# A fused decoder layer: where the third stage's weights lie, when they are loaded, and two steps inside the stage

### What does this kernel compute?

```python
x = x + attn(ln(x))                    # stage 1: 16 heads of 16, causal
x = x + xattn(ln(x), ctx_1024)         # stage 2: 16 heads of 64, 512 + 1024 keys
x = x + ffn(ln(x))                     # stage 3 (first half) and the experts

def mha(x, Wqkv, bqkv, Wo, bo):        # in ffn: attention over 4 batches, per position
    q, k, v = split(x @ Wqkv.T + bqkv, 3)
    scores = einsum("bhqd,bhkd->bhqk", q, k) / sqrt(64)
    o = einsum("bhqk,bhkd->bhqd", softmax(scores), v)
    return o @ Wo.T + bo
y = layer_norm(x + mha(x), g1, be1)
z = layer_norm(y + moe(y), g2, be2)    # argmax(y @ Wg.T) picks one of 8 experts
```

### What does the change do?

The third stage's weight and row buffers are allocated behind a pad of 2944 floats per partition, so that they lie above the second stage's buffers. Their loads are issued at the start of stage 2, ahead of those of the first pair; g2, be2 and the routing constants stay after stage 2 and are counted by another semaphore. On ScalarE, `exp_c(0)` stands ahead of `qkv_out(1)`. The bias of v is no longer added by TensorE with `ones_r` and `bq_r`, but as the per-partition bias of the copy of the turned attention output, `oT_c` (the weights of a softmax add up to one).

```diff
--- before.py
+++ after.py
@@ -45,6 +45,7 @@
 FT = DF // P
 
 
+PAD_C = 2944
 MT = (B * S + E * (P - 1)) // P
 STEPS = MT - 1
 assert MT % 2 == 1
@@ -168,15 +169,7 @@
         route_c = sb("route_c", [P, NT + E * E + MT])
         lane = sb("lane", [P, 1])
         ctx_c = ExitStack()
-        wqkv_c = sb("wqkv_c", [P, KT, 3 * D], ctx=ctx_c)
-        wo_c = sb("wo_c", [P, KT, D], ctx=ctx_c)
-        wg_c = sb("wg_c", [P, KT, E], ctx=ctx_c)
-        bqkv = sb("bqkv", [P, 3 * D], ctx=ctx_c)
-        bo_c = sb("bo_c", [P, D], ctx=ctx_c)
-        g1 = sb("g1", [P, D], ctx=ctx_c)
-        be1 = sb("be1", [P, D], ctx=ctx_c)
-        rank = sb("rank", [P, E], ctx=ctx_c)
-        bq_r = sb("bq_r", [64, 3 * D], F32R, ctx=ctx_c)
+        bq_r = sb("bq_r", [64, 2 * D], F32R, ctx=ctx_c)
         ones_r = sb("ones_r", [64, P], F32R, ctx=ctx_c)
         stats_c = sb("stats_c", [P, 2, B, 6], ctx=ctx_c)
         mv_c = sb("mv_c", [P, 2 * TPB, B, 2], ctx=ctx_c)
@@ -196,6 +189,16 @@
         lgm = sb("lgm", [P, NT], ctx=ctx_c)
         lge = sb("lge", [P, NT, E], ctx=ctx_c)
         lgi = sb("lgi", [P, NT], ctx=ctx_c)
+        above_b = sb("above_b", [P, PAD_C], ctx=ctx_c)
+        wqkv_c = sb("wqkv_c", [P, KT, 3 * D], ctx=ctx_c)
+        wo_c = sb("wo_c", [P, KT, D], ctx=ctx_c)
+        wg_c = sb("wg_c", [P, KT, E], ctx=ctx_c)
+        bqk = sb("bqk", [P, 2 * D], ctx=ctx_c)
+        bv_c = sb("bv_c", [P, KT], ctx=ctx_c)
+        bo_c = sb("bo_c", [P, D], ctx=ctx_c)
+        g1 = sb("g1", [P, D], ctx=ctx_c)
+        be1 = sb("be1", [P, D], ctx=ctx_c)
+        rank = sb("rank", [P, E], ctx=ctx_c)
         ctx_c.close()
 
         x1 = sb("x1", [P, 2, X1_LEN])
@@ -398,6 +401,12 @@
                 sp.dma_start(lng[:, :], io["ln_g"]).then_inc(load_b, 16)
                 sp.dma_start(lnb[:, :], io["ln_b"]).then_inc(load_b, 16)
                 sp.dma_start(bo_b[:, :], row(io["b_bo"], D)).then_inc(load_b, 16)
+                for dst, src in ((wqkv_c, "c_wqkv"), (wo_c, "c_wo"), (wg_c, "c_wg")):
+                    sp.dma_start(dst[:, :, :], io[src].rearrange("(k p) n -> p k n", p=P)).then_inc(load_c, 16)
+                for dst, src, n in ((bqk, "c_bqk", 2 * D), (bo_c, "c_bo", D), (g1, "c_g1", D), (be1, "c_be1", D),
+                                    (rank, "rank", E)):
+                    sp.dma_start(dst[:, :], row(io[src], n)).then_inc(load_c, 16)
+                sp.dma_start(bv_c[:, :], io["c_bv"]).then_inc(load_c, 16)
                 with sp.Fori(0, B * PAIRS) as i:
                     b = sp.snap(i // PAIRS)
                     hp = sp.snap(i % PAIRS)
@@ -418,11 +427,8 @@
                 sp.wait_ge(zero_set, 1 + 1)
                 sp.dma_start(sorted_y.rearrange("(j p) d -> p j d", p=P),
                              zeros[:, :].unsqueeze(1).broadcast_to([P, MT, D])).then_inc(zeroed, 16)
-                for dst, src in ((wqkv_c, "c_wqkv"), (wo_c, "c_wo"), (wg_c, "c_wg")):
-                    sp.dma_start(dst[:, :, :], io[src].rearrange("(k p) n -> p k n", p=P)).then_inc(load_c, 16)
-                for dst, src, n in ((bqkv, "c_bqkv", 3 * D), (bo_c, "c_bo", D), (g1, "c_g1", D), (be1, "c_be1", D),
-                                    (g2, "c_g2", D), (be2, "c_be2", D), (rank, "rank", E)):
-                    sp.dma_start(dst[:, :], row(io[src], n)).then_inc(load_c, 16)
+                for dst, src, n in ((g2, "c_g2", D), (be2, "c_be2", D)):
+                    sp.dma_start(dst[:, :], row(io[src], n)).then_inc(load_e, 16)
                 sp.dma_start(route_c[:, :], row(io["route"], NT + E * E + MT)).then_inc(load_e, 16)
                 for dst, src in ((lane, "lane"), (before, "before"), (ones, "ones")):
                     sp.dma_start(dst[:, :], io[src]).then_inc(load_e, 16)
@@ -792,7 +798,7 @@
                 def oT_c_out(p):
                     for k in range(KT):
                         a.wait_ge(c_otr, p * KT + k + 1)
-                        a.activation(oT_c[:, k, :], ps[:, 6 + k, :], ACT.Copy).then_inc(c_oT, 1)
+                        a.activation(oT_c[:, k, :], ps[:, 6 + k, :], ACT.Identity, bias=bv_c[:, k:k + 1]).then_inc(c_oT, 1)
 
                 def yT_out(p):
                     for k in range(KT):
@@ -802,12 +808,13 @@
                     a.activation(lg[:, :, :].rearrange("p (s q) e -> p q s e", s=B)[:, p, :, :],
                                  ps[:, 6, 0:B * E].rearrange("p (s e) -> p s e", e=E), ACT.Copy).then_inc(c_lg_out, 1)
 
+                a.wait_ge(load_c, 16 * 9)
                 uT_out(0)
                 qkv_out(0)
                 uT_out(1)
+                exp_c(0)
                 qkv_out(1)
                 uT_out(2)
-                exp_c(0)
                 oT_c_out(0)
                 exp_c(1)
                 qkv_out(2)
@@ -1055,11 +1062,11 @@
                 dve_pair(B * PAIRS - 1, B - 1, False)
             end_stage(v, 2)
             if last_stage >= 3:
-                v.wait_ge(load_c, 160)
+                v.wait_ge(load_c, 16 * 9)
                 v.wait_ge(c_setup, 2)
-                v.tensor_copy(bq_r[0:1, :], bqkv[0:1, :]).then_inc(c_setup, 1)
+                v.tensor_copy(bq_r[0:1, :], bqk[0:1, :]).then_inc(c_setup, 1)
                 v.wait_ge(c_setup, 3)
-                v.tensor_tensor(bq_r[32:33, :], bqkv[32:33, :], cast(bq_r[0:1, :]), ALU.subtract).then_inc(c_setup, 1)
+                v.tensor_tensor(bq_r[32:33, :], bqk[32:33, :], cast(bq_r[0:1, :]), ALU.subtract).then_inc(c_setup, 1)
                 v.tensor_copy(ones_r[:, :], cast(ones_r[:, :])).then_inc(c_setup, 1)
                 tiles = lambda ap: ap[:, :, :].rearrange("p (s q) d -> p q s d", s=B)
 
@@ -1208,7 +1215,7 @@
                     .then_inc(c_arg, 1)
             end_stage(v, 3)
             if last_stage >= 3:
-                v.wait_ge(load_e, 16 * 4)
+                v.wait_ge(load_e, 16 * 6)
                 v.wait_ge(r_ps, 1 + 1)
                 v.wait_ge(c_arg, 6)
 
@@ -1539,7 +1546,7 @@
                 pe_pair(B * PAIRS - 1, False)
             end_stage(pe, 2)
             if last_stage >= 3:
-                pe.wait_ge(load_c, 160)
+                pe.wait_ge(load_c, 16 * 9)
                 pe.wait_ge(c_setup, 5)
 
                 def turn_u(n):
@@ -1566,10 +1573,9 @@
                         half = slice((t % 2) * D, (t % 2 + 1) * D)
                         if n > 0 and t % 2 == 0:
                             pe.wait_ge(c_qkv, (n - 1) * 6 + B + t // 2 + 1)
-                        pe.matmul(ps[:, 4 + t // 2, half], ones_r[:, :], bq_r[:, 2 * D:3 * D], start=True, stop=False)
                         for k in range(KT):
                             last = pe.matmul(ps[:, 4 + t // 2, half], uT[:, k, t * P:(t + 1) * P], wqkv_c[:, k, 2 * D:3 * D],
-                                             start=False, stop=k == KT - 1)
+                                             start=k == 0, stop=k == KT - 1)
                         if t % 2:
                             last.then_inc(c_qkv_ps, 1)
 
@@ -1627,7 +1633,7 @@
             end_stage(pe, 3)
             if last_stage >= 3:
 
-                pe.wait_ge(load_e, 16 * 4)
+                pe.wait_ge(load_e, 16 * 6)
                 pe.wait_ge(c_arg, 6)
                 pe.matmul(ps[:, 0, 0:NT * E], before[:, :], emask[:, :, :].rearrange("p t e -> p (t e)"),
                           start=True, stop=False)
@@ -1717,7 +1723,7 @@
         "b_wq": a["L0_xattn_Wq"], "b_wk": a["L0_xattn_Wkv"][:, :inner], "b_wv": a["L0_xattn_Wkv"][:, inner:],
         "b_wm": a["L0_xattn_Wm"], "b_wo": a["L0_xattn_Wo"],
         "c_wqkv": a["L0_ffn_Wqkv"].T, "c_wo": a["L0_ffn_Wo"].T, "c_wg": a["L0_ffn_Wg"].T,
-        "c_bqkv": a["L0_ffn_bqkv"], "c_bo": a["L0_ffn_bo"],
+        "c_bqk": a["L0_ffn_bqkv"][:2 * D], "c_bv": a["L0_ffn_bqkv"][2 * D:].reshape(KT, P).T, "c_bo": a["L0_ffn_bo"],
         "c_g1": a["L0_ffn_g1"], "c_be1": a["L0_ffn_be1"], "c_g2": a["L0_ffn_g2"], "c_be2": a["L0_ffn_be2"],
         "rank": np.arange(E, dtype=np.float32),
         "route": np.concatenate([np.arange(NT) * P, np.tril(np.ones((E, E)), -1).ravel(), np.arange(MT)]).astype(np.float32),
```

### What does the profiler show before the change?

The page is one execution under the profiler, slowest core; times in us unless marked ns, Lnnn a source line. Parts: engine busy times, 40 slices in busy tenths (PEclk is TensorE's granted clock), DMA queues, the critical chain, the costliest instruction groups (busy, mean ns, idle before and its releaser), DMA issues.

```text
span 2651.5 us, 34984 instructions
## 1 busy us (share of the span) xinstructions
PE 2153.5 (81%) x11262; PEld 1421.7 (54%) x11262; DVE 1491.6 (56%) x2194; ACT 1278.0 (48%) x2324; POOL 733.9 (28%) x763
## 2 busy tenths in 40 slices
PE   4437777748999999999999999999999966846891
PEld 2225565625655655656656556556556543546881
DVE  4877767645646646556556556466466537930115
ACT  1236666615655655655656556556556531202220
POOL 1223434331322312312312213213223122323223
PEclk8659999969999999999999999999999987858996
DMA  1000000001101001001001001011010020006882
GB/s 54 0 0 0 0 0 0 0 28 32 44 26 47 30 26 51 26 26 51 26 26 51 26 26 51 26 34 43 26 50 27 26 72 11 0 30 248 305 291 87
DMA packets 75130, 127.51 MB, mean 48 GB/s; under 512 B 7521, under 2 KB 59361, under 8 KB 69217
## 3 DMA queue, kind: packets, MB, share of 16 engines
q1 hardware_dynamic: 66944, 71.65, 8.6%
q0 software_dynamic: 8160, 55.54, 6.0%
HBM read 116.95 MB, written 10.22 MB: 48 GB/s over the span
## 4 chain that ended last, share of the span: by engine, by line
PE 53%; DVE 18%; issue 12%; ACT 9%; DMA 3%; POOL 2%; SPq 1%; DVEq 1%; POOLq 0%; ACTq 0%
PE ps L1469 13%; PE ps L1442 11%; PE ps L1417 9%; PE ps L1520 5%; ACT prob_a L668 3%; PE ps L1666 3%; ACT q_dup L738 3%; DVE q_dup L1015 3%; DMA ys<-sorted_y 2%; DVE k_st L1025 2%; DVE nmax L992 2%; PE ps L1529 2%; DVE nmax_a L933 2%; PE ps L1380 2%; PE ps L1361 2%
## 5 line engine op out<-in xcount | busy, mean ns | idle before, releaser
L521 POOL TENSOR_SCALAR prob<-prob,rinv 128x1536 f32<-128x1536 f32 x256 | 396.6, 1549 | 1169.3 <-DVE rinv L997 1169.3
L1442 PE MATMUL ps<-k_st,q_dup 128*128 128x512 f32 x1536 | 465.9, 422 | 62.9 <-DVE k_st L1025 51.8
L719 ACT ACTIVATE prob<-ps,nmax 128x1536 f32<-128x1536 f32 x256 | 394.8, 1542 | 205.1 <-DVE nmax L992 205.1
L992 DVE TENSOR_REDUCE nmax<-ps 128x1 f32<-128x1536 f32 x256 | 448.1, 1750 | 74.4 <-PE ps L1442 58.4
L1469 PEld LDWEIGHTS ps<-ident,prob 128*128 128x128 f32 x3072 | 362.1, 141 | 188.7 <-issue 100.5
L1469 PE MATMUL ps<-ident,prob 128*128 128x128 f32 x3072 | 445.2, 277 | 10.2 <-ACT probT L730 8.1
L730 ACT ACTIVATE probT<-ps 128x512 f32<-128x512 f32 x512 | 288.5, 595 | 316.3 <-PE ps L1469 316.3
L1520 PE MATMUL ps<-probT,v_b 128*64 128x512 f32 x1536 | 343.7, 596 | 0.3 <-DVE probT L1007 0.3
L1007 DVE COPY probT<-ps 128x512 f32<-128x512 f32 x256 | 177.1, 692 | 280.5 <-PE ps L1469 280.5
L1442 PEld LDWEIGHTS ps<-k_st,q_dup 128*128 128x128 f32 x1536 | 261.2, 190 | 136.6 <-DVE k_st L1025 69.2
L1015 DVE SCALAR_TENSOR_TENSOR q_dup<-ps,q_dup 64x512 fp32r<-64x512 f32 x128 | 88.2, 689 | 245.5 <-ACT q_dup L738 242.5
(11 more groups left out here) (211 smaller groups left out, 2878.8 us busy)
## 6 DMA issues: line engine op xcount, KB each, us to landing
memT<-in_ctxT SPq DMA_DIRECT2D x32, 1024.0 KB, 5.5
wq_s<-in_b_wq SPq DMA_DIRECT2D x32, 128.0 KB, 2.2
wk_s<-in_b_wk SPq DMA_DIRECT2D x32, 128.0 KB, 2.3
wm_s<-in_b_wm SPq DMA_DIRECT2D x32, 128.0 KB, 2.5
wv_s<-in_b_wv SPq DMA_DIRECT2D x32, 128.0 KB, 5.3
wo_s<-in_b_wo SPq DMA_DIRECT2D x32, 128.0 KB, 2.1
sorted_y<-zeros SPq DMA_DIRECT2D x1, 2944.0 KB, 11.1
ys<-sorted_y SPq DMA_DIRECT2D x23, 128.0 KB, 2.9
```

The costliest lines, as they stand in the source:

```text
L521: g.tensor_scalar(prob[:, u % NPROB, :], prob[:, u % NPROB, :], rinv[:, u:u + 1], 1.0, ALU.mult, ALU.mult)\
L719: a.activation(prob[:, u % NPROB, :], ps[:, 3 * (u % 2):3 * (u % 2) + 3, :], ACT.Exp, bias=nmax[:, u:u + 1], accum_out=rsum[:, u:u + 1]).t ...
L992: v.tensor_reduce(nmax[:, u:u + 1], ps[:, 3 * (u % 2):3 * (u % 2) + 3, :] .rearrange("p a n -> p (a n)"), AX, ALU.max, negate=True).then_i ...
L1442: last = pe.matmul(ps[:, 3 * (u % 2) + c, :], q_dup[:, h, part, qt * P:(qt + 1) * P], k_st2[:, h, c * 512:(c + 1) * 512], start=part == 0, ...
```

### How fast was the old version?

| what | value |
|---|---|
| time, median of 3 runs | 2660.48 us (2657.99 to 2666.28) |
| the profiled execution's own time | 2653.42 us |
| its span | 2651.5 us |
| mean granted TensorE clock | 0.921 |
| busy: PE, DVE, ACT, POOL | 81%, 56%, 48%, 28% |
| chain that ended last: PE, DVE, "issue", ACT, DMA | 53%, 18%, 12%, 9%, 3% |

### Did it help?

New time over old: 0.987, so faster.

The changed kernel took 2627.2 us (median of 4 runs, 2617.42 to 2631.93) against 2659.23 us before: the ratio is 0.987, 95% interval 0.9836 to 0.9904, which is 32 us less. Measured once more on another occasion it was 2625.31 against 2657.43 us, ratio 0.988 (0.9847 to 0.9912).

What follows compares the result with a forecast made beforehand. The prediction took the kernel around the change to be bound by one chain through a hand-over. Its terms, 18.5 + 12.4 + 1.3 + 2.8 = 35.0 us off 2660.5, gave 2625.5 us, range 2617 to 2634.

Steps and rivals of the forecast that it cites:

- The main cause: Hand-over from stage 2 to stage 3: with the weights already there, the statistics start near 2174.3, 18.5 us less.
- I count nothing: Start of stage 2: moved loads, 17.7 us as a block, cost nothing because the layer norms come before the pair's weights.
- The exponentials: Part 0 of stage 3: moved ahead of part 1's copies, they bring its weighing and projection about 12.4 us earlier.
- only those of part 2 count, 1.3 us: Stage 3: of the removed bias products only part 2's save time, 1.3 us; those of parts 0 and 1 fall into the former wait.
- with a shorter pause most of that goes: TensorE's first products of stage 3, at half clock after nearly 28 us waiting: 2.8 us saved, bias products beside them included.
- strongest way to slower: Loads delay stage 2's layer-norm row, repaying 17.7 us; exponentials delay part 1's copies; code loading shows 5 us or more: 2666 us; slower 0.02.

### Why the prediction came out, and where it did not

The time of 2625.5 us that was forecast stands against 2627.2 and 2625.31 us measured. Three of its steps still missed, and the number is near in part by luck: the exponentials gave more than was put down for them, while the bias products, the clock and the stage before gave less or took something back.

Some words for what follows. The statistics are VectorE's first work on the layer norm of stage 3. The first score product is VectorE's first multiplication of queries with keys. A residual sum is VectorE's addition of a part's output projection, which TensorE has left in PSUM; there are four, one for each part.

**The main cause, right.** The gain is a wait of VectorE, and all engines behind it, for ten transfers that were issued only once stage 2 was over. The prediction put the statistics 18.5 us earlier. They start 2.2 us behind the last sum of stage 2 instead of 21.2, which is 19.0 us. With the loads alone put back behind stage 2 the statistics start at 19.2 us and the time to the first routing product is 170.3 us instead of 152.6 and 151.7. So 16.9 us of the hand-over come from fetching early and 2.1 us from two rows fewer and a shorter one to wait for. The Trainium skill, "DMA: Bandwidth & Descriptors", section "Rules for kernel authors", says to issue a transfer early and wait on its semaphore late; this case's trace agrees, with those 16.9 us.

**No price in stage 2, wrong step: "I count nothing".** The forecast was that the moved loads have room because the layer norms come first. But the layer norms themselves wait for a row, `bo_b`, which is issued just ahead of the moved loads. It lands 4.4 to 5.3 us after its issue in the five traces with early loads, and 3.0 to 3.1 us in the three without. GpSimd holds up the first layer norm until a counter shows this row and two others landed, though in the trace after it reads `bo_b` itself only from 576.6 us on, 24.8 us after the landing. The delay goes through the layer norms to TensorE's first products with a pair's weights:

| kernel | third stage's loads | from the start of stage 2 to those products | the 16 products | stage 2 |
|---|---|---|---|---|
| before | late | 39.6 | 9.6 | 1624.1 |
| before, exponentials moved up alone | late | 39.6 | 9.5 | 1623.7 |
| changed, loads alone put back | late | 39.6 | 9.5 | 1623.8 |
| changed | early | 41.0 | 8.5 | 1624.1 |
| changed, second trace | early | 41.1 | 10.2 | 1625.7 |
| changed, exponentials alone put back | early | 41.0 | 8.9 | 1624.4 |
| changed, bias of v put back on TensorE | early | 41.8 | 9.8 | 1626.2 |
| changed, TensorE kept busy in its pauses | early | 41.6 | 9.9 | 1626.3 |

All numbers are in us. Behind these products the rest of stage 2 takes 1574.4 to 1574.9 us in all eight traces, so the delay of 1.4 to 2.2 us is kept to the end. Only the 16 products themselves, quick in two traces, hide it there. On average stage 2 is 1.5 us longer with the early loads.

**The exponentials, right, and larger than the 12.4 us forecast.** Moved alone in the kernel before, they shorten the time from the end of stage 2 to the first routing product from 185.6 to 171.1 us, 14.5 us, and the time of the kernel from 2655.72 to 2642.15 us. 12.8 us of it come ahead of the first residual sum. Another 2.8 us come between the first two sums, where VectorE was busy 27.4 of 30.6 us before and is 27.3 of 27.8 us now: TensorE had been the later engine there, and is no more. About 1 us is lost again between the last two sums.

**The bias of v, a step that was not borne out: "only those of part 2 count, 1.3 us".** That is what the bias products taken off TensorE were to be worth beside the early exponentials. The 2.8 us between the first two sums, which the 1.3 us were to be a part of, come with the exponentials alone, with every bias product still in place. Behind the first score product the kernel with the bias products and early exponentials takes 128.95 us, the changed kernel 130.61 and 128.91. With the loads late in both, it is 128.95 us with the products and 130.91 without. On top of the early exponentials the removal of the products thus has no gain from there on that these traces could show; only 0.6 us of a shorter set-up is plain. In the one trace of the changed kernel with the products put back, the step between the first two sums is 1.5 us longer, which would be the 1.3 us; TensorE's projection had run slowly there, 5.41 us, where it took 3.72 in the kernel with the same products and a step of 27.79 us. In the old order it would have counted: there the products held the copies ahead of the exponentials, and since they also slowed their neighbours a part's v products took 5.56 us with them and 3.62 without. With the exponentials alone put back in the changed kernel VectorE's wait for them is 8.4 us, where it was 12.5 with the products, and that kernel's time to the first routing product is only 7.4 to 8.3 us longer, not 12: the two moves save in part the same wait.

**TensorE's clock, wrong step: "with a shorter pause most of that goes", 2.8 us.** Between the statistics and the first score product the kernel before needs 20.8 us, the changed one 19.8 and 20.6, so the term is 1.0 or 0.2 us. TensorE's pause shrank from 28 to 9 us, and the clock still fell in it. The granted clock and busy time of the changed kernel around that point (columns: from:to, length, busy us and count of PE, PEld, DVE, ACT, POOL, PEclk, DMA share, GB/s):

```profile
2170.50:2178.00 7.50, 0.00 (x0) 0.00 (x0) 6.42 (x26) 0.00 (x0) 3.18 (x5) 0.73 0.75 251
2178.00:2180.00 2.00, 1.94 (x8) 1.57 (x8) 1.93 (x10) 0.60 (x1) 0.09 (x1) 0.50 1.04 348
2180.00:2184.80 4.80, 4.12 (x6) 1.57 (x6) 4.73 (x15) 0.60 (x2) 2.83 (x2) 0.56 0.89 178
2184.80:2192.00 7.20, 7.20 (x17) 3.01 (x18) 5.54 (x11) 1.97 (x4) 0.23 (x1) 1.00 0.04 9
```

The clock column falls within the pause, is at 0.50 (1.2 GHz) for the transposes and at 0.56 for the products behind them, and reads 1.00 (2.4 GHz) in the last stretch, from 2184.80 us. The first four tiles of q and k products took 12.1 us before, and 11.1 and 11.9 us in the two traces of the changed kernel. With the pause filled by products that nobody reads they take 9.5 us. So the amount at stake, some 2.6 us, is real; the shorter pause freed only 1.0 or 0.2 of it.

**What the prediction did not have.** A further 1.6 us (0.9 in the second trace) goes between the last two residual sums, where the last projection took 5.12 us at a granted clock of 0.72 before and 6.57 us at 0.56 after. TensorE's pause ahead of this part was 4.2 us in both, and why the clocks differ is not shown. The row before, and the row after:

```profile
2336.70:2341.90 5.20, 5.12 (x16) 3.97 (x16) 0.00 (x0) 0.01 (x1) 0.00 (x0) 0.72 0.00 0
```

```profile
2301.20:2307.90 6.70, 6.57 (x16) 4.98 (x16) 0.01 (x1) 0.02 (x1) 0.00 (x0) 0.56 0.00 0
```

In sum, with the two traces of the changed kernel: 19.0 at the hand-over, 1.0 and 0.2 for the start, 11.8 and 12.8 to the first residual sum, 2.8 behind it, less 1.6 and 0.9 at the last one: 33.0 and 33.9 us, where 35.0 were forecast. Against the one profile before, stage 2 takes back nothing in the first trace and 1.5 us in the second, which leaves 32.9 and 32.3. The measured times moved by 32.0 and 32.1 us. Of the strongest way to slower that the prediction named (loads repaid in stage 2, exponentials holding up ScalarE, code loading) the first part did show, through the very row that it named, but at 1.5 us and not at 17.7. The rest did not: the first residual sum came earlier, not later.

What stays open is whether the bias on ScalarE is worth anything at all beside the early exponentials. Each biased copy took 0.69 us where the plain one took 0.60, two on the path of a part. The single trace with the products back is 1.2 us longer, 0.6 of it set-up, and two traces of one and the same kernel differ by 0.9.

### What carries over to other kernels?

Where a stage opens with a block of loads behind a meeting point of all engines, the whole block is on the path, and a place for it above the live buffers lets it be fetched in the stage before. Here that saved 16.9 us at the hand-over and cost some 1.5 us in that stage. Look there for a transfer just ahead of the moved block that the first work waits for, and whether that work needs it or only counts it; to wait for the row later, or to issue the block behind it, was not tried. Look also at which of the loads the first work really needs. A small operation standing in an in-order stream behind another part's copies can hold the busiest engine for longer than all its own work. Two changes that shorten the same wait must be costed together, from the order in which each engine comes last, and not added.

### What did the runs show of the hardware?

- Pauses cost TensorE its clock, but their length alone does not tell how much. After pauses of 1.5 us the output projection of part 0 took 3.72 us in one kernel and 5.41 in another; after a pause of 5.57 us it took 6.76, 5.59 and 5.29 us in three traces. With the pause filled it was 3.72 again. The granted clock read 1.00 throughout in the first of them, and 0.50 and 0.57 in the changed kernel. In the kernel before the projection of part 1 took 6.62 us at a granted clock of 0.50 and then 0.57, though the pauses on the way to it were all under 1 us. So taking products off TensorE ahead of a wait can give back much of what it saves: two parts' bias products were worth 3.9 us, the pause grew from 1.5 to 5.6 us without them, and the projection behind it took up to 3.0 us longer. The Trainium skill, "TensorE: Matmul & The Clock Gate", section "Why this matters for your kernels", says that an idle gap between bursts of products puts the clock back to its lower level; the traces agree for the pauses of 5.57 us, and have slow products behind shorter ones too. Its Part 1, on the clock gate, says that the number of slow products varies from run to run; the traces agree, with 6.76 and 5.59 us for the same projection in two traces of one kernel.
- A bias product of 0.31 us cost 0.49 us: with four of them the v products of a part took 5.56 us, without them 3.62.
- The copy out of PSUM with a bias from a [128, 1] buffer took 687 ns, the plain copy of the same 128x512 elements 597 ns. The Trainium skill, "ScalarE: Activation LUTs", section "What ACT_TABLE_LOAD costs", gives about 93 ns for such an operand; the trace agrees, with 90.
- The experts' part, which nothing here touches, took between 294.2 and 306.9 us in eight traces. That is more than any effect inside the stage but the two large ones.
